# The count of mask entries outside the band, summed across partitions by TensorE in place of GpSimd

## The edit

The GpSimd instruction that sums over partitions, `partition_all_reduce`, goes. TensorE multiplies a 128 x 128 matrix of ones by the column of 128 counts, behind the first tile's transposes, and leaves the sum in column 0 of the PSUM bank xb0; VectorE makes the flag from there. GpSimd fills the matrix of ones with a memset among the constants, and `attn_lo` of the last two tiles follows without the sum ahead of it.

```diff
--- before.py
+++ after.py
@@ -33,7 +33,6 @@
 ALU = mybir.AluOpType
 ACT = mybir.ActivationFunctionType
 AX_X = mybir.AxisListType.X
-RADD = bass.bass_isa.ReduceOp.add
 
 P = 128
 EPS = 1e-5
@@ -43,7 +42,7 @@
 SMALL_LOADS = 16 * 6
 IDENTITIES = 4
 CONST_STEPS = 24
-CONSTS = 13
+CONSTS = 14
 FILL_STEPS = 9
 RANK_PAD = 32
 
@@ -107,6 +106,7 @@
         pick_f = ln1[:, 0:2 * P].rearrange("p (n c) -> p n c", c=P)
         ident = sb("ident", [P, P], F32)
         ident_b = sb("ident_b", [P, P], BF16)
+        ones = sb("ones", [P, P], F32)
         a_t = sb("a_t", [P, ktiles, arows], F32)
         b_t = sb("b_t", [arows, d], F32)
         xa = sb("xa", [arows, P], F32)
@@ -123,7 +123,7 @@
         cst = sb("cst", [P, 24], F32)
         dsplit = sb("dsplit", [P, 3], BF16)
         nnz = sb("nnz", [P, 2, ktiles], F32)
-        nnz_d = sb("nnz_d", [P, ktiles + 2], F32)
+        nnz_d = sb("nnz_d", [P, ktiles + 1], F32)
         starts = sb("starts", [P, nstart], I32)
         lsel = sb("lsel", [P, 16], F32)
         flags = sb("flags", [1, 4], I32)
@@ -453,6 +453,9 @@
                     last.then_inc(attn_ready, 1)
                     if isinstance(s, int) and s == ktiles - 1:
                         transposes(ln1[:, :], G_LN1_0, ln1_done, 1)
+                        pe.wait_ge(nnz_step, 2 * ktiles + 2)
+                        pe.matmul(xb[0][:, 0:1], ones[:, :], nnz_d[:, ktiles:ktiles + 1], start=True,
+                                  stop=True).then_inc(nnz_all, 1)
 
             pe.wait_ge(const_done, IDENTITIES)
             for n in range(2):
@@ -989,7 +992,7 @@
                         ctx_round(s - 2, p)
 
                         dve.wait_ge(nnz_all, 1)
-                        dve.tensor_scalar(flags[0:1, 0:1], nnz_d[0:1, ktiles + 1:ktiles + 2], 0.0, None,
+                        dve.tensor_scalar(flags[0:1, 0:1], xb[0][0:1, 0:1], 0.0, None,
                                           ALU.is_gt).then_inc(flags_ready, 1)
                         ln_lo(ln1t, G_LN1_0)
                     elif at_least(s, 1) and below(s, ktiles - 2):
@@ -1224,6 +1227,7 @@
             cmemset(pick_f, 0.0)
             cmemset(powc[:, 0:1], EPS)
             cmemset(powc[:, 1:2], -0.5)
+            cmemset(ones[:, :], 1.0)
             pool.wait_ge(const_done, CONSTS - 4)
             for row, done in ((0, CONSTS - 2), (32, CONSTS)):
                 for n in range(2):
@@ -1260,15 +1264,8 @@
                 attn_lo(s - 1, 1)
                 w1_lo(s + 1, 1)
                 rsqrt_of(0, 0)
-                outside_windows()
                 attn_lo(s, 0)
                 attn_lo(s + 1, 1)
-
-            def outside_windows():
-
-                pool.wait_ge(nnz_step, 2 * ktiles + 2)
-                pool.partition_all_reduce(nnz_d[:, ktiles + 1:ktiles + 2], nnz_d[:, ktiles:ktiles + 1], P,
-                                          RADD).then_inc(nnz_all, 1)
 
             blocks(0)
             with pool.Fori(1, ktiles // 2 - 1) as j:
```

## The computation

```python
# step 1: a masked product of two weights, used as a matrix
attn = jnp.einsum('ds,td->st', w1, w2) * sparse_mask      # 1024 x 1024
y = jnp.einsum('bds,st->bdt', layernorm(x), attn) + b2
x = x + gelu(y)
# step 2: both operands rounded to 0..255 steps
x = x + fake_quant(layernorm(x)) @ fake_quant(ctx)        # ctx 2 x 1024 x 1024
# step 3: a dense layer, and adapters where lora_start_indices ask for them
x = x + layernorm(x) @ weight.T + bias (+ lora)
```

## The kernel as it stood

| what | before |
|---|---|
| time, three runs | 258.5, 260.24, 260.38 us (median 260.24) |
| profiled execution, span | 258.5 us |
| TensorE matmul busy | 216.6 us (84%) |
| VectorE busy | 171.6 us (66%) |
| ScalarE busy | 108.3 us (42%) |
| GpSimd busy | 71.3 us (28%) |
| TensorE matmul busy from 59 to 65 us | 0.00 us |
| DMA share from 59 to 65 us | 1.01 |

### Profiler output for the unedited kernel

The page is one execution under the profiler, slowest core; times in us unless marked ns, Lnnn a source line. Parts: engine busy times, 40 slices in busy tenths (PEclk is TensorE's granted clock), DMA queues, the critical chain, the costliest instruction groups (busy, mean ns, idle before and its releaser), DMA issues.

```text
span 258.5 us, 3923 instructions
## 1 busy us (share of the span) xinstructions
PE 216.6 (84%) x1272; PEld 177.6 (69%) x1280; DVE 171.6 (66%) x304; ACT 108.3 (42%) x146; POOL 71.3 (28%) x114
## 2 busy tenths in 40 slices
PE   0579859770569769999997998999899899999995
PEld 0479849770558468766875786697688669768883
DVE  0497656880539999999879678577767847446311
ACT  2536677944039584896426413311320331130000
POOL 5325544640034015204141025016003401503100
PEclk9999986997599999999999999999999999999999
DMA  5897999989204760406600400220040020020031
GB/s 129 305 381 228 339 393 337 328 277 378 82 0 166 228 251 11 164 10 239 243 0 1 164 3 0 82 83 0 0 162 0 0 81 4 0 84 1 0 115 50
DMA packets 17418, 34.39 MB, mean 133 GB/s; under 512 B 1778, under 2 KB 9970, under 8 KB 17396
## 3 DMA queue, kind: packets, MB, share of 16 engines
q1 hardware_dynamic: 14656, 26.74, 29.6%
q10 hardware_dynamic: 2740, 7.35, 8.1%
HBM read 29.89 MB, written 4.19 MB: 132 GB/s over the span
## 4 chain that ended last, share of the span: by engine, by line
PE 41%; DVE 26%; issue 12%; DMA 8%; POOL 6%; ACT 4%; ACTq 1%; DVEq 1%; POOLq 0%; SPq 0%
PE fb L621 17%; DMA raw<-in_L_attn_w 8%; PE xb L571 7%; DVE ln L941 6%; PE tb L432 6%; PE yb L549 5%; DVE bn L934 5%; PE yb L451 4%; DVE wt_lo L915 3%; POOL lnw L1248 3%; DVE xt L1067 3%; DVE craw L929 2%; POOL rstd L1238 2%; DVE lnw L915 2%; DVE xt L1104 2%
## 5 line engine op out<-in xcount | busy, mean ns | idle before, releaser
L621 PE MATMUL fb<-wt_hi,lnw 128*128 128x512 f32 x256 | 84.1, 397 | 0.0
L621 PEld LDWEIGHTS fb<-wt_hi,lnw 128*128 128x128 f32 x256 | 48.1, 188 | 9.9 <-DVE lnw L915 0.2
L621 PE MATMUL fb<-wt_lo,lnw 128*128 128x512 f32 x128 | 49.9, 390 | 0.0
L1236 POOL TENSOR_TENSOR veps<-mv,powc 128x1 f32<-128x1 f32 x24 | 5.1, 213 | 118.0 <-DVE mv L937 117.7
L451 PE MATMUL yb<-wt_hi,lnw 128*128 (+2 forms) x128 | 29.4, 321 | 3.8 <-POOL lnw L1248 3.8
L549 PE MATMUL yb<-attn_hi,lnw 128*128 128x200 f32 (+2 forms) x160 | 31.8, 285 | 0.9 <-POOL attn_lo L1243 0.9
L934 DVE BATCH_NORM_STATS2 bn<-xt 128x6 f32<-128x512 f32 (+1 forms) x48 | 30.8, 683 | 2.4 <-issue 0.9
L941 DVE TENSOR_SCALAR ln<-xt,mv,rstd 128x1024 f32<-128x1024 f32 (+1 forms) x16 | 21.1, 1318 | 16.7 <-POOL rstd L1238 16.7
L699 ACT ACTIVATE lnw<-tb 128x512 fp32r<-128x512 f32 x32 | 17.4, 597 | 31.4 <-PE tb L432 31.3
L571 PE MATMUL xb<-q,q1t 128*128 128x512 bf16 x120 | 28.2, 379 | 1.8 <-ACT q1t L792 1.3
L549 PEld LDWEIGHTS yb<-attn_hi,lnw 128*128 128x128 f32 x160 | 27.2, 199 | 1.4 <-POOL attn_lo L1243 1.2
(11 more groups left out here) (84 smaller groups left out, 324.0 us busy)
## 6 DMA issues: line engine op xcount, KB each, us to landing
raw<-in_L_attn_w SPq DMA_DIRECT2D x16, 512.0 KB, 7.2
craw<-in_ctx ACTq DMA_DIRECT2D x8, 512.0 KB, 5.3
xt<-in_x SPq DMA_DIRECT2D x8, 512.0 KB, 3.9
raw<-in_L_ffn_weight SPq DMA_DIRECT2D x8, 512.0 KB, 6.6
craw<-in_ctx SPq DMA_DIRECT2D x8, 512.0 KB, 4.4
out<-xt SPq DMA_DIRECT2D x7, 512.0 KB, 2.9
fbuf<-in_L_attn_sparse_mask ACTq DMA_DIRECT2D x6, 512.0 KB, 6.3
fbuf<-in_L_attn_sparse_mask SPq DMA_DIRECT2D x2, 512.0 KB, 8.3
```

Of the source, the lines that this page charges most:

```text
L621: last = pe.matmul(fb[h][:, :], ln3_buffer(i)[:, l, k, :], wt[r][:, k, cols], start=(k == 0 and m == 0), stop=(k == ktiles - 1 and m == 2))
```

## Forecast, written ahead of the run

The prediction took the hand-over's chain of waits, with two GpSimd silences around the all-reduce, to delay the first mix. It summed 260.2 - 10.4 + 0.2 = 250.0 us and predicted 249.8 us, between 247.3 and 252.3 us.

## Timing with the edit

The kernel now needs 3.1% less time.

Before: 258.18 to 260.38 us, median 259.37 of four runs. After: 247.98 to 252.6 us, median 251.28 of four. The ratio is 0.9692, with a 95% interval of 0.9609 to 0.9775: 8.0 us less by the ratio. The profiled execution of after took 251.09 us and its span is 249.3 us, so an execution's time is some 1.8 us longer than its span, as in every execution on record that has both. The time of the profiled execution of before is therefore not its span of 258.5 us, but one of the two near 260.3 us.

What follows compares the result with a forecast made beforehand.

Steps and rivals of the forecast that it cites:

- The size of the saving: Whole kernel: 260.2 - 10.4 + 0.2 = 250.0 us, the 0.2 us being added.
- the 10.4 us forecast for that point: First mix ending 10.1 us earlier, plus 0.3 us from the second tile being ready before the mix ends.
- The silences are the loading of the custom instruction and the return.: GpSimd gaps of 7.20 and 7.28 us around the all-reduce are its loading and return; both vanish with the matmul.
- The flag 0.7 us after the counts, the mix 2.6 us after them.: Counts complete at 57.76 us, flag at about 58.5 us, first mix starting at about 60.4 us.
- The first mix takes 4.2 us, as the second does.: First mix takes about 4.2 us, read from the second, and ends at 64.6 in place of 74.67 us, 10.1 us earlier.
- The second tile gives 0.3 us more.: Normalised second tile no longer hangs on GpSimd and is ready before the first mix ends; may give 0.3 us more.
- The lead passes through to the end.: Behind the first mix nothing external seems to set the pace, VectorE busy 14.26 of 15 us, so the shift reaches the end.
- The rival, that silences stay and the time is about 261 us.: Silences come from DMA transfers or a staying code load, TensorE's wait lengthens the path; within 1% 0.03, over 1% slower 0.02.

Runs made afterwards that it cites:

- the change once more: The kernel after the change, run again with no edit beside the kernel before; 248.13 to 253.05 us, median 251.64, ratio 0.9566.

## Looking back

### Why the prediction was right, and where it was off

**The main cause.** Before, GpSimd's sum over partitions ran 0.40 us but was enclosed by two silences, 10.49 us ahead of it (7.20 us of that after the counts were complete) and 7.34 us behind it, and the flag, the last two attn_lo and the second tile's rstd all hung on GpSimd. The trace of before has it so:

```profile
64.96 0.40 POOL L1270 PARTITION_ALL_REDUCE nnz_d<-nnz_d  x1 [10.49 <-issue]
...
72.71 1.32 POOL L1243 TENSOR_TENSOR attn_lo<-attn_f,attn_hi 128x272 fp32r<-128x272 f32 x2 [7.34 <-issue]
...
74.97 0.81 DVE L941 TENSOR_SCALAR ln<-xt,mv,rstd 128x1024 f32<-128x1024 f32 x1 [5.88 <-POOL rstd L1238]
```

With the sum gone from GpSimd the time fell from 259.37 to 251.28 us, ratio 0.9692; with it put back beside the matmul, its result unused and the flag early, it was back at 260.51 us, ratio 1.0043; with an ordinary multiply on GpSimd in its place and the matmul kept, it was 251.07 us, ratio 0.9592. Together these show the cause. The prediction of 249.8 us, with a range of 247.3 to 252.3 us, named it, and the measured median of 251.28 us lies inside.

**The size of the saving.** Too large: 10.2 us were forecast (260.2 to 250.0 us by the sum) and 8.1 us came, as the difference of the medians. The median lies inside the range partly by luck: the kernel before also had a median 0.9 us lower than the 260.24 us of the three runs that the sum started from, which took off part of the miss. In the two traces the change gave 10.03 us up to the transposes of the second tile (10.78 us less the 0.75 us from ahead of it), near the 10.4 us forecast for that point, by two errors that nearly cancel: the mix gave less and the second tile more. What was lost after that is the clock, below.

**"The silences are the loading of the custom instruction and the return."** Held as a cost of changing over. With an ordinary multiply in its place both vanished, with the DMA engines as full as before; with two sums in a row the second took 0.46 us and had no silence; with attn_lo moved ahead of the sum the first silence moved behind attn_lo and lasted 8.36 us, the last 3 us of it with the DMA engines nearly idle (share 0.07). The Trainium skill, GPSIMD Engine Reference, section 2.1 Instruction dispatch, says that the first call to a freshly loaded kernel pays an instruction-memory load of about 6 us with no visible profile instruction. The traces agree in kind; the silence they show is longer, 8.36 to 10.49 us since the last ordinary instruction, and a second one of 6.66 to 7.34 us comes when ordinary instructions return. That code is carried in these silences was not seen itself, only that in the eight traces they come with each such change-over and that GpSimd has no other silence of this kind.

**The flag 0.7 us after the counts, the mix 2.6 us after them.** Held: 0.66 us and 2.55 us. The sum on TensorE took 0.38 us, and the memset of ones 0.20 us at 2.94 us, where GpSimd had time to spare.

**The first mix takes 4.2 us, as the second does.** This step failed. It took 5.66 us: TensorE had been idle for 2.11 us, and the granted clock was 0.50 (1.2 GHz) from 59.5 to 62.5 us. The term was read from a mix at full clock, though the trace of before already showed the first mix starting at half clock: its first matmul took 0.79 us there, and 0.50 us in the second mix. Three more traces in which nothing on GpSimd held the first mix have it at 5.81 us (the change once more) and 7.72 us (twice, with the ordinary multiply, at half clock throughout). The mix's end came 9.45 us earlier in the two traces, 8.70 us without the 0.75 us that the part ahead of the change had given this execution, and not 10.1 us.

**The second tile gives 0.3 us more.** Undersized: 1.33 us. Before, VectorE's normalising waited 5.88 us for the late rstd, and the transposes of the second tile began 1.16 us after the mix; after, they begin 0.17 us before its last matmul ends.

**The lead passes through to the end.** Held from 75 to 137 us (10.78, then 10.81 us), then 1.59 us were lost. In both executions TensorE had been idle for 1.86 us ahead of the same eight transposes; behind them the granted clock stayed at 1.00 before and was 0.59 over three microseconds after. The clock fell at this point also in the second trace of the kernel after and in two traces with TensorE's program of before (the ordinary multiply alone, and two sums in a row), after 1.87 to 2.01 us idle; it stayed at 1.00 with the sum put back and with attn_lo ahead of the sum, after 1.88 and 1.87 us. So kernels with and without the change had it: it differs from one execution to the next, and nothing here makes it a cost of the change.

**The rival, that silences stay and the time is about 261 us.** Ruled out: after the change no gap over 0.6 us is left between the counts and the first mix, with a DMA share of 1.00 from 59.5 to 62.5 us, and with an ordinary multiply in the sum's place there was none on GpSimd either.

**What the forecast did not see.** TensorE's own start behind the branch on the flag can stall. With the ordinary multiply on GpSimd and TensorE's program unchanged, the flag was early, yet in the one trace TensorE began 6.52 us after it, and the four times spread from 250.65 to 259.98 us. With the same multiply and the matmul with ones (two passes) kept in TensorE's program it began 1.87 us after the flag, at 251.07 us (ratio 0.9592); those four times lie from 248.94 to 252.87 us, measured on another chip. In the three stalled traces the next instruction transfer on queue 8 started only behind the flag, in the other five ahead of it (56 to 57 us after the change, flag at 57.67 us). So it seems, from few executions, that part of the change's reliable gain comes with how TensorE's instructions lie or arrive, which the diff does not mention. The traces of before and after are both without the stall (1.85 and 1.89 us from the flag to the first mix), so the 9.2 us between their spans hold none of it; how often the kernel before stalls is not known. Three traces have TensorE's program of before and a sum on GpSimd; why the transfer came early in one of them, that of the kernel before itself, and why it comes early in all traces with the matmul, stays open.

### What to carry to other kernels

Look at the silences on both sides of a custom GpSimd instruction, not at its own row: here 0.40 us of work stood in 18 us without any other GpSimd work, 3.3 us of it spent waiting for the counts anyway, and everything queued behind it. One column is summed across partitions by a matmul with ones in 0.38 us; where GpSimd must do it, put it where GpSimd has nothing urgent for that long on either side. When a wait ahead of a branch is removed, check in several executions that the engine really starts behind the branch, and price the work behind an idle stretch at half clock as well as at full.

### What the runs showed of the hardware

- Changing GpSimd from ordinary to custom instructions showed 8.36 to 10.49 us without an instruction since the last ordinary one, in four traces, and the change back 6.66 to 7.34 us. The second came with the DMA engines nearly idle, as this stretch of before shows (DMA share 0.02):

```profile
67.00:75.00 8.00, 6.42 (x32) 5.74 (x32) 2.01 (x5) 0.89 (x2) 2.07 (x4) 0.74 0.02 5
```

- The first silence seems to begin at the last ordinary instruction and not at the wait for the input: counted from the counts it was 5.00, 5.16 and 7.20 us, and 9.42 us where attn_lo still ran behind the counts; counted from the last ordinary instruction the same four are 9.48, 8.45, 10.49 and 8.36 us, which lie closer together. That is inferred from these ends alone.
- TensorE began 4.15, 4.60 and 6.52 us after the flag where the transfer on queue 8 came behind it (starts near 64.6, 68.4 and 63.1 us), against 1.85 to 2.14 us elsewhere. The longest of the three was the one with full DMA engines, where the transfer itself started 4.1 us after the flag against 1.7 us in the others; in each, TensorE's first matmul came 2.4 to 2.9 us after the transfer's start. The Trainium skill, Runtime: NRT & Kernel Launch, section Instruction fetch mechanics, says that a taken branch whose target is not in the instruction memory's present window forces a DMA fetch of that page before execution goes on. The traces agree with that in order: flag, one packet of 0.02 MB on queue 8, first matmul. That queue 8 is TensorE's, and that TensorE waited for this packet, is inferred from this timing.
- The same idle time of 1.86 us ahead of the same work was followed by full clock in one execution and by a granted clock of 0.59 over three microseconds in another. Over all eight traces such an idle time of 1.86 to 2.01 us at this point was followed by a lower clock in four and by full clock in three; in the eighth it was 1.13 us, and the clock stayed full.
